# Graph attention on eight cores: the direct row sums as columns on later tiles, and features through five PSUM banks

## The chip, the cores and the metric

The kernel runs on the 8 cores of one Trainium2 chip. Each core makes 1024 of the 8192 output rows, with no exchange between cores. A core has five engines that run their own instruction streams: TensorE (PE, with its weight loads shown apart as PEld), VectorE (DVE), ScalarE (ACT), GpSimd (POOL) and SyncE (SP). The time of a run is that of its slowest core, in microseconds; lower is better.

## The reference

A graph attention layer, a residual and a layer norm, on N = 8192 nodes with 128 features:

```
h = x @ W
e = leaky_relu((h @ a_src)[:, None] + (h @ a_dst)[None, :], 0.2)
valid = (adj > 0) & (h.sum(1) != 0)[None, :]
att = softmax(where(valid, e, -1e9), 1), zero where not valid
attention = where(att >= 1e-4, att, 0) * valid.sum(1)   (rows with no att over 1e-4: zero)
out = layernorm(x + elu(h + attention @ h))
```

## The kernel before, in words

A core's 1024 rows are cut into three chunks of 384, 384 and 256 rows (the columns of a transposed tile); the 8192 nodes are 64 tiles of 128. The exponential of the leaky ReLU is factored: for tile j and chunk c the weights are `max(rho, b_j) * mask`, where rho belongs to the row and b, D and E to the node. So for each of the 64 tiles of a chunk

- DVE makes the weights (L866, a 128x384 float32 tile in q_sb); for tiles 19, 31, 43 and 55 of chunk 0 POOL does it (L554, L558); the 0/1 mask of four tiles is made first by DVE (L763) or, for units 9, 11, 13 and 14 of chunk 0, by ACT (L705), from the adjacency that POOL loads (L498);
- ACT makes the branch (L658): 0 or 1 in bfloat16, whether the weight came from rho or from b;
- PE adds up row statistics in one PSUM bank, with the mask (L1241) and the branch (L1249) as stationary operand and 4 or 7 columns moving.

Stage 0 of the program does this for the 64 tiles of chunk 0, and beside it the features: PE makes h four tiles at a time (L1165, 16 groups), ACT copies each group out of PSUM (L613), and POOL scales it (L536). Each engine's order is its program order, written out by loops: PE issues the statistics of tile j and, after tiles 2, 5, 8, ..., the next group of h; ACT copies group g ahead of the branch of tile 3g + 1. A group of h may be issued when the bank that it goes to has been copied, so PE runs three groups ahead of ACT (NHB = 3).

On 14 even tiles of chunk 0, the **direct** tiles, ACT makes no branch. There PE multiplies the float32 weights by D: D is the stationary operand (128x1) and the 384 weights move (L1256), into one row of a PSUM bank. At the end ACT copies that row (L717) and three small matmuls turn it into a column of the statistics (L1266).

Stage 0 ends when DVE can read the statistics (L884, row_sums). A chain follows: POOL works out the threshold tau (L575 to L589), DVE ends it (L895, L898), PE spreads it over partitions (L1282), ACT copies it (L666). Then the main loop runs over chunks: DVE or ACT and POOL zero the weights under the threshold (L877, L697, L545), PE multiplies them with D-scaled h (L1296, the products), and all engines make the next chunk's weights and statistics between.

Two small places also matter. DVE stops at tile 8 (L833) for the least of d, which PE turns from a column to a row (L1216); and `keep_busy` issues matmuls of ones on PE (L1143) before the input has arrived.

Of the kernel before, what the change touches and what calls it, by code (L numbers as in the profile page):

```python
# [13 lines left out]
def factored_attention(nc, flag, xT, x_own, adjT, W_a, out):  # L14
# [53 lines left out]
    OUT_AT = 3  # L68
    WARM = (7, 1, 1)


    DIRECT = tuple(range(26, 54, 2))
    DIRECT_COPY_AT, DIRECT_TURN_AT = 59, 62
    POOLED = (19, 31, 43, 55)
    POOL_LEAD = 5
    RHO_AT = 10
    SPREAD_AT = 8
# [3 lines left out]
    MASK_LEAD = 2  # L81
    GATE_AT = 40
    ACT_MASKED = (9, 11, 13, 14)
# [9 lines left out]
    ROWS = 32 * (QUADS - 1) + 3  # L93
    NHB = 3
    ALPHA, THR, EPS = 0.2, 1e-4, 1e-5
# [10 lines left out]
    with ctx:  # L106
# [31 lines left out]
        x_col = sb("x_col", [P, 2, NR])  # L138
        direct_row = sb("direct_row", [1, WIDTHS[0]])
        rho_col = sb("rho_col", [P, NR])  # L140
# [35 lines left out]
        o_ps = bank("o_ps")  # L176
        h_ps = [acc_ps[0], acc_ps[1], o_ps]
        s_ps, k_ps = rho_ps, tau_ps[0]
# [424 lines left out]
        def _(act):  # L603
# [13 lines left out]
            for g in range(NQ):  # L617
                act.wait_ge(rows_done, g + 1)
                nc.scalar.copy(sd_rows[:, g * 512:(g + 1) * 512], h_ps[g % NHB][0:ROWS, :])\
                  .then_inc(rows_copied, 1)  # L620
# [99 lines left out]
            made, shown = NT, 0  # L720
            for c in range(NC):
                for j in range(NT):
                    for g in range(made, weights_until(c, j - 1)):
                        branches(g // NT, g % NT)
                        if g == NT + TAU_COPY_AFTER - 1:
                            tau_copy(0)
                        if g == NT + RHO_AT:
# [31 lines left out]
        def _(dve):  # L759
# [6 lines left out]

            for bank in h_ps:
                nc.vector.memset(bank[:, :], 0.0).then_inc(banks_zeroed, 1)
# [216 lines left out]
            for c in range(NC):  # L985
                for j in range(NT):
# [12 lines left out]
                    if c + 1 < NC and j == ODD_AFTER[c + 1]:  # L999
                        odd_tau(c + 1)  # L1000
                    if j == GATE_AT:
                        row_gate(c)
# [19 lines left out]
            def plain_start():  # L1022

                nc.vector.tensor_scalar(d_low[:, :], valid[:, :], -1.0, BIG, ALU.add, ALU.mult)\
                  .then_inc(lowered, 1)
                dve.wait_ge(lowered, 1)
                nc.vector.tensor_tensor(d_low[:, :], d_low[:, :], d_col, ALU.add).then_inc(lowered, 1)
                dve.wait_ge(out_stored, 16 * (NC - 1))
                for g in range(NH):
                    dve.wait_ge(h_again, g + 1)  # L1030
                    group = h_ps[g % NHB][:, :].rearrange("p (t f) -> p t f", f=F)
# [106 lines left out]
        def _(pe):  # L1138
            def keep_busy(times):

                ones = ones_col[:, :].broadcast_to([P, P])
                for _ in range(times):
                    nc.tensor.matmul(rho_ps[0][:, 0:P], ones, ones, start=True, stop=True)  # L1143

            pe.wait_ge(ones_ready, 1)
            keep_busy(WARM[0])
# [4 lines left out]
            keep_busy(WARM[1])  # L1151
# [3 lines left out]
            keep_busy(WARM[2])  # L1155
            pe.wait_ge(Wa_copied, 1)

            def h_group(g):
                if g >= NHB:
                    pe.wait_ge(h_copied, g + 1 - NHB)  # L1160
                else:
                    pe.wait_ge(rows_copied, NQ)
                for t in range(HB):
                    j = g * HB + t
# [18 lines left out]

            pe.wait_ge(banks_zeroed, NHB)
            for g in range(NQ):
                if g >= NHB:
                    pe.wait_ge(rows_copied, g + 1 - NHB)
                for q in range(QUADS):
# [3 lines left out]
                    if b * 512 % XC == 0:  # L1192
                        pe.wait_ge(x_loaded[b * 512 // XC], 16)
                    last = nc.tensor.matmul(h_ps[g % NHB][32 * q:32 * q + 3, :], Wa[:, :],  # L1194
                                            xT_sb[:, b * 512:(b + 1) * 512], start=True, stop=True)
# [17 lines left out]
            spread_s(NRC[0], 4)  # L1213
            pe.wait_ge(least_ready, 1)
            pe.wait_ge(K_ready, 2)
            nc.tensor.transpose(k_ps[0:1, 0:P], d_least[:, :], ident[:, :]).then_inc(least_turned, 1)  # L1216

            def row_stats(c, j):
# [9 lines left out]
                if g == 0:  # L1228
# [4 lines left out]

                    pe.wait_ge(rho_link, 1)
                if j == 0 and c == 1:
                    pe.wait_ge(cols_copied, NQ + 1)
                if j == 0 and c == 2:
# [24 lines left out]
            def direct_turned():  # L1262

                pe.wait_ge(direct_copied, 1)
                for i in range(NRC[0]):
                    nc.tensor.matmul(stat_ps[0][:, SK * i + 7:SK * i + 8],  # L1266
                                     direct_row[:, i * P:(i + 1) * P], ones_col[0:1, :],
                                     start=False, stop=True, skip_group_check=True)

# [72 lines left out]
            def plain_start():  # L1342
                pe.wait_ge(out_ready, NR)
                pe.wait_ge(x_again, 16 * NX)
                for g in range(NH):
                    if g >= NHB:
                        pe.wait_ge(h_kept, g + 1 - NHB)
                    for t in range(HB):
                        j = g * HB + t
                        last = nc.tensor.matmul(h_ps[g % NHB][:, t * F:(t + 1) * F],  # L1350
                                                xT_sb[:, j * P:(j + 1) * P], W_sb[:, :],
# [91 lines left out]
```

## Time and profile before

| what | value |
|---|---|
| median of 3 runs | 224.76 us (224.64 to 225.99) |
| the profiled execution, its own time | 224.3 us |
| its span on the slowest core (core 3) | 222.4 us (221.1 to 222.4 over the cores) |
| busy: PE, DVE, ACT, POOL | 89%, 82%, 72%, 62% |
| PE's weight loads (PEld) | 59% |

The busy shares are averages over stages that differ: an engine that is the bound in one stage waits in another. The profile also gives the clock granted to PE, as a share of 2.4 GHz: 1.00 is 2.4 GHz, 0.50 is 1.2 GHz. A row of the timeline gives the start, the time from the first start to the last end, and the number of instructions; neighbours overlap, so that what a group of instructions costs is the distance from its start to the next start. A float32 matmul is two instructions, each with its own weight load.

### The profile page before, as it was taken

To read this page: it belongs to the slowest core of one execution; us is meant where nothing else is said; L and a number is where in the kernel's file an instruction comes from. 1 tells how busy PE (TensorE), PEld (TensorE's weight loads), DVE (VectorE), ACT (ScalarE), POOL (GpSimd) and SP (SyncE) were. 2 spreads that over 40 slices of the span, in tenths; PEclk is the share of its full clock that TensorE was granted. 3 is DMA by queue.
4 is the path that set the end of the run, shared out by engine and by line. 5 is a ranking of instruction groups with operands and counts; after the bars stand their busy time and mean duration, and the time that the engine had idled before them with its cause. 6 is when DMAs were issued, how large, how long until landed. Compare 5 with 4: busy or idle time off the path is not lost.

```text
span 222.4 us, 4638 instructions; the slowest of 8 cores (221.1 to 222.4 us)
## 1 busy us (share of the span) xinstructions
PE 197.2 (89%) x1635; PEld 132.1 (59%) x1635; DVE 182.4 (82%) x422; ACT 161.1 (72%) x326; POOL 137.8 (62%) x199
## 2 busy tenths in 40 slices
PE   8577939989997599999999999999999999999950
PEld 7015839856536446656566655666565657888830
DVE  2011999999992899999999499999999568999933
ACT  3121699999968889999999979999969917821010
POOL 2034397999751478888988876976938867920000
PEclk9999788999997559999999999999999999999995
DMA  6999999999699967755855414566600003000011
GB/s 139 323 281 191 157 153 154 144 140 154 88 146 146 153 115 126 126 85 96 141 97 94 83 24 88 94 97 94 97 1 1 0 4 94 1 0 3 35 41 32
DMA packets 6511, 22.47 MB, mean 101 GB/s; under 512 B 720, under 2 KB 1232, under 8 KB 6480
## 3 DMA queue, kind: packets, MB, share of 16 engines
q0 software_dynamic: 4608, 16.78, 48.9%
q1 hardware_dynamic: 1872, 5.31, 7.9%
q8 instruction: 15, 0.25, 0.5%
q14 instruction: 16, 0.13, 0.2%
HBM read 38.34 MB, written 0.52 MB: 175 GB/s over the span
## 4 chain that ended last, share of the span: by engine, by line
PE 64%; DVE 15%; DMA 6%; ACT 6%; POOL 3%; issue 3%; SPq 2%; DVEq 0%; ACTq 0%
PE acc_ps L1296 47%; DVE q_sb L866 8%; DMA q_sb<-in_xT 6%; PE stat_ps L1241 5%; PE tau_ps L1256 4%; PE stat_ps L1249 4%; DVE mask L763 3%; ACT branch L658 3%; POOL q_sb L545 3%; SPq L454 2%; PE acc_ps L1165 1%; ACT above L697 1%; DVE q_sb L877 1%; PE tau_ps L1203 1%; PE stat_ps L1266 1%
## 5 line engine op out<-in xcount | busy, mean ns | idle before, releaser
L1296 PE MATMUL acc_ps<-q_sb,hD 128*128 128x384 f32 (+1 forms) x384 | 123.4, 468 | 0.9 <-POOL q_sb L545 0.8
L658 ACT ACTIVATE branch<-q_sb,b_steep 128x384 bf16<-128x384 f32 (+1 forms) x178 | 94.5, 574 | 9.3 <-DVE q_sb L866 7.0
L545 POOL TENSOR_TENSOR q_sb<-q_sb,above 128x384 f32<-128x384 f32 (+1 forms) x94 | 83.7, 908 | 21.2 <-ACT above L697 19.4
L866 DVE SCALAR_TENSOR_TENSOR q_sb<-rho_ps,b_col,mask 128x384 f32<-128x384 f32 (+1 forms) x188 | 96.0, 560 | 0.1
L1296 PEld LDWEIGHTS acc_ps<-q_sb,hD 128*128 128x128 f32 x384 | 70.2, 192 | 34.3 <-POOL q_sb L545 9.5
L697 ACT ACTIVATE above<-tau_row,E_steep 128x384 bf16<-128x384 f32 (+1 forms) x94 | 54.6, 592 | 1.1 <-POOL q_sb L545 0.2
L1241 PEld LDWEIGHTS stat_ps<-mask_parts,mask 128*128 128x128 bf16 x512 | 29.0, 97 | 30.1 <-ACT branch L658 15.9
L1241 PE MATMUL stat_ps<-mask_parts,mask 128*128 128x4 bf16 (+1 forms) x512 | 32.1, 167 | 9.8 <-ACT branch L658 5.2
L877 DVE SCALAR_TENSOR_TENSOR q_sb<-tau_ps,E_even,q_sb 128x256 f32<-128x256 f32 (+1 forms) x70 | 32.9, 514 | 2.1 <-ACT tau_row L666 2.1
L498 POOL DMA_DIRECT2D mask<-in_adjT x32 | 20.0, 634 | 21.4 <-DMA q_sb<-in_xT 13.0
L1249 PE MATMUL stat_ps<-branch_parts,branch 128*128 128x7 bf16 x470 | 29.2, 167 | 0.0
L763 DVE TENSOR_SCALAR mask<-mask 128x1536 bf16<-128x1536 bf16 (+2 forms) x28 | 27.0, 965 | 0.1
L1249 PEld LDWEIGHTS stat_ps<-branch_parts,branch 128*128 128x128 bf16 x470 | 23.6, 96 | 0.0
L877 DVE SCALAR_TENSOR_TENSOR q_sb<-rho_ps,E_even,q_sb 128x384 f32<-128x384 f32 x28 | 16.6, 607 | 0.0
L536 POOL TENSOR_TENSOR hD<-hD,D_sb 128x512 f32<-128x512 f32 x14 | 15.3, 1108 | 0.2
L1165 PE MATMUL acc_ps<-W_a_sb,q_sb 128*128 128x128 f32 x88 | 14.2, 314 | 0.0
L1165 PEld LDWEIGHTS acc_ps<-W_a_sb,q_sb 128*128 128x128 f32 x88 | 12.5, 222 | 1.4 <-issue 1.3
L777 DVE COPY cols<-stat_ps 128x12 f32<-128x12 f32 x8 | 0.8, 162 | 13.3 <-PE stat_ps L1180 13.3
L1256 PE MATMUL tau_ps<-q_sb,D_sb 128*1 128x384 f32 x28 | 11.3, 484 | 0.0
L673 ACT COPY oT<-acc_ps 128x384 f32<-128x384 f32 (+1 forms) x3 | 1.3, 437 | 11.1 <-PE acc_ps L1296 11.1
L1194 PE MATMUL acc_ps<-q_sb,Wa 128*3 128x512 f32 x20 | 5.1, 592 | 3.9 <-DMA q_sb<-in_xT 3.8
L884 DVE TENSOR_REDUCE sums<-stat_ps 128x3 f32<-128x9 f32 (+1 forms) x3 | 0.5, 167 | 9.7 <-PE stat_ps L1249 9.7
(130 smaller groups left out, 120.3 us busy)
## 6 DMA issues: line engine op xcount, KB each, us to landing
mask<-in_adjT POOLq DMA_DIRECT2D x16, 384.0 KB, 8.0
mask<-in_adjT POOLq DMA_DIRECT2D x8, 768.0 KB, 7.4
q_sb<-in_xT SPq DMA_DIRECT2D x8, 512.0 KB, 9.3
mask<-in_adjT POOLq DMA_DIRECT2D x8, 512.0 KB, 5.7
q_sb<-in_x_own SPq DMA_DIRECT2D x1, 512.0 KB, 3.7
out_dram<-q_sb SPq DMA_DIRECT2D x2, 192.0 KB, 2.1
out_dram<-q_sb SPq DMA_DIRECT2D x1, 128.0 KB, 2.6
W_a_sb<-in_W_a SPq DMA_DIRECT2D x1, 65.0 KB, 2.3
```

Source lines behind the costliest of these rows:

```text
L498: pool.dma_start(mask_unit(n), adjT[c][n - UNIT0[c]]).then_inc(adj_loaded[slot(n)], 16)
L545: nc.gpsimd.tensor_tensor(place, place, above[:, m % NB, 0:WIDTHS[c]], ALU.mult)\
L658: nc.scalar.activation(branch[:, n % NV, 0:WIDTHS[c]], weights_of(c, j)[0], ACT.Sigmoid, bias=b_steep[:, j:j + 1], scale=STEEP).then_inc(b ...
L697: nc.scalar.activation(above[:, m % NB, 0:WIDTHS[c]], tau_row[:, c % 2, 0:WIDTHS[c]], ACT.Sigmoid, bias=E_steep[:, j:j + 1], scale=-STEEPER)\
L763: nc.vector.tensor_scalar(mask_unit(n), mask_unit(n), 0.0, None, ALU.is_gt)\
L866: nc.vector.scalar_tensor_tensor(out=place, in0=rho_ps[c % 2][:, 0:WIDTHS[c]], scalar=b_col[:, j:j + 1], in1=mask_of(c, j), op0=ALU.max, o ...
L877: nc.vector.scalar_tensor_tensor(out=place, in0=tau_ps[c % 2][:, 0:WIDTHS[c]], scalar=E_even[:, j:j + 1], in1=place, op0=ALU.is_le, op1=AL ...
L1165: last = nc.tensor.matmul(h_ps[g % NHB][:, t * F:(t + 1) * F], xT_sb[:, j * P:(j + 1) * P], W_sb[:, :], start=True, stop=True)
L1241: last = nc.tensor.matmul(stat[:, SK * i + 3:SK * i + (4 if direct else 7)], m[:, i * P:(i + 1) * P], mask_parts[:, j, 3:4 if direct else ...
L1249: last = nc.tensor.matmul(stat[:, SK * i:SK * i + 7], branch[:, at, i * P:(i + 1) * P], branch_parts[:, j, :], start=False, stop=(j == NT ...
L1256: last_direct = nc.tensor.matmul(k_ps[0:1, 0:WIDTHS[0]], D_sb[:, j, :], weights_of(c, j)[0], start=(j == DIRECT[0]), stop=(j == DIRECT[-1]))
L1296: nc.tensor.matmul(acc_ps[c % 2][:, 0:WIDTHS[c]], hD[:, j, :], weights_of(c, j)[0], start=(j == 0), stop=(j == NT - 1)).then_inc(mm_done, 1)
```

## The change

- The direct tiles are 34, 36, ..., 60 instead of 26, 28, ..., 52.
- A direct sum is made as columns: for each of the three 128-row parts of the chunk the float32 weights (128x128) are the stationary operand and D (128x1) moves, straight into the column of the statistics. The row of PSUM, ACT's copy of it and the turning matmuls go.
- h goes through five banks instead of three: the two more are a statistics bank and a rho bank that chunk 1 needs later. So ACT's copy of rho for chunk 1 moves from tile 10 to tile 46, behind the last copy of h, and the statistics of chunk 1 wait for that copy.
- After the first five groups of h PE issues ten matmuls of ones (128x128, float32), and only then turns the least of d.
- The two small operations of row_gate are issued at tiles 40, 62 and 30 of the chunks' loops instead of 40 in each. (The three banks of the first rows and the four of the fallback path, which this data does not take, get names of their own.)

```
-    DIRECT = tuple(range(26, 54, 2))
-    DIRECT_COPY_AT, DIRECT_TURN_AT = 59, 62
+    WARM_START = 10
+    DIRECT = tuple(range(34, 62, 2))
-    RHO_AT = 10
+    RHO_AT = (46, 10)
-    GATE_AT = 40
+    GATE_AT = (40, 62, 30)
-    NHB = 3
+    NRB, NPB, NHB = 3, 4, 5
...
-        h_ps = [acc_ps[0], acc_ps[1], o_ps]
+        h_ps = [acc_ps[0], acc_ps[1], o_ps, stat_ps[1], rho_ps[1]]
+        rows_ps = h_ps[:NRB]
...
             def rho_copy(c):
                 act.wait_ge(rho_rows_ready, 1)
+                if c == 1:
+                    act.wait_ge(h_copied, NH)
...
-                if j == DIRECT_COPY_AT:
-                    act.wait_ge(direct_done, 1)
-                    nc.scalar.copy(direct_row[:, :], k_ps[0:1, 0:WIDTHS[0]]).then_inc(direct_copied, 1)
-                if j == RHO_AT:
+                if j == RHO_AT[0]:
                     rho_copy(1)
...
-            pe.wait_ge(least_ready, 1)
-            pe.wait_ge(K_ready, 2)
-            nc.tensor.transpose(k_ps[0:1, 0:P], d_least[:, :], ident[:, :]).then_inc(least_turned, 1)
...
-                    if j == DIRECT[0]:
-                        pe.wait_ge(span_link, 2)
-                    last_direct = nc.tensor.matmul(k_ps[0:1, 0:WIDTHS[0]], D_sb[:, j, :], weights_of(c, j)[0],
-                                                   start=(j == DIRECT[0]), stop=(j == DIRECT[-1]))
-                    if j == DIRECT[-1]:
-                        last_direct.then_inc(direct_done, 1)
+                    for i in range(NRC[c]):
+                        last = nc.tensor.matmul(stat[:, SK * i + 7:SK * i + 8],
+                                                weights_of(c, j)[0][:, i * P:(i + 1) * P], D_sb[:, j, :],
+                                                start=False, stop=(j == DIRECT[-1]), skip_group_check=True)
                 last.then_inc(stat_done, 1)
...
             for g in range(NHB):
                 h_group(g)
+            pe.wait_ge(K_ready, 2)
+            keep_busy(k_ps, WARM_START)
+            pe.wait_ge(least_ready, 1)
+            nc.tensor.transpose(k_ps[0:1, 0:P], d_least[:, :], ident[:, :]).then_inc(least_turned, 1)
             for j in range(NT):
-                if j == DIRECT_TURN_AT:
-                    direct_turned()
                 row_stats(0, j)
```

On PE, from the last spreading of s to the statistics of tile 0, in the kernel before:

```order
L1173 MATMUL rho_ps<-ident,cols 128x128 x4
L1216 MATMUL tau_ps<-ident,d_least 1x128
L1165 MATMUL acc_ps<-W_a_sb,q_sb 128x128 x8
L1165 MATMUL o_ps<-W_a_sb,q_sb 128x128 x4
L1241 MATMUL stat_ps<-mask_parts,mask 128x4 x3
```

and in the changed kernel:

```order
L1172 MATMUL rho_ps<-ident,cols 128x128 x4
L1164 MATMUL acc_ps<-W_a_sb,q_sb 128x128 x8
L1164 MATMUL o_ps<-W_a_sb,q_sb 128x128 x4
L1164 MATMUL stat_ps<-W_a_sb,q_sb 128x128 x4
L1164 MATMUL rho_ps<-W_a_sb,q_sb 128x128 x4
L1140 MATMUL tau_ps<-ones_col 128x128 x10
L1297 MATMUL tau_ps<-ident,d_least 1x128
L1236 MATMUL stat_ps<-mask_parts,mask 128x4 x3
```

Eight more matmuls of h and ten of ones now stand ahead of the turned d_least and of the first statistics.

On PE, among the direct tiles, in the kernel before (a direct tile has a mask of 128x1; L1165 is a group of h):

```order
L1241 MATMUL stat_ps<-mask_parts,mask 128x1 x3
L1256 MATMUL tau_ps<-q_sb,D_sb 1x384
L1241 MATMUL stat_ps<-mask_parts,mask 128x4 x3
L1249 MATMUL stat_ps<-branch_parts,branch 128x7 x3
L1165 MATMUL acc_ps<-W_a_sb,q_sb 128x128 x4
L1241 MATMUL stat_ps<-mask_parts,mask 128x1 x3
L1256 MATMUL tau_ps<-q_sb,D_sb 1x384
```

and in the changed kernel, from the last group of h (behind tile 32) on:

```order
L1164 MATMUL acc_ps<-W_a_sb,q_sb 128x128 x4
L1236 MATMUL stat_ps<-mask_parts,mask 128x4 x3
L1244 MATMUL stat_ps<-branch_parts,branch 128x7 x3
L1236 MATMUL stat_ps<-mask_parts,mask 128x1 x3
L1249 MATMUL stat_ps<-D_sb,q_sb 128x1 x3
L1236 MATMUL stat_ps<-mask_parts,mask 128x4 x3
L1244 MATMUL stat_ps<-branch_parts,branch 128x7 x3
```

The one matmul of 384 columns became three of one column, and behind tile 32 no group of h stands between the direct tiles any more: from there to the products every matmul of stage 0 has 1, 4 or 7 columns.

On ACT, around the last copies of h (L613) and the masks that ACT makes (L705), in the kernel before:

```order
L705 ACTIVATE mask<-mask,edge_col 128x1536
L658 ACTIVATE branch<-q_sb,b_steep 128x384
L613 COPY hD<-acc_ps 128x512
L658 ACTIVATE branch<-q_sb,b_steep 128x384
L705 ACTIVATE mask<-mask,edge_col 128x1536
L658 ACTIVATE branch<-q_sb,b_steep 128x384 x9
L717 COPY direct_row<-tau_ps 1x384
```

and in the changed kernel (L611 is the copy of h, L647 that of rho):

```order
L705 ACTIVATE mask<-mask,edge_col 128x1536
L658 ACTIVATE branch<-q_sb,b_steep 128x384
L611 COPY hD<-acc_ps 128x512
L647 COPY rho_ps<-rho_row 128x384
L658 ACTIVATE branch<-q_sb,b_steep 128x384
L705 ACTIVATE mask<-mask,edge_col 128x1536
L658 ACTIVATE branch<-q_sb,b_steep 128x384 x16
```

The branches that ACT no longer makes are those of later tiles, so more branches stand ahead of these masks than before.

## Rows read from the trace of the kernel before

**Rows 1.** Page, 40 equal slices of 5.56 us: the clock granted to PE, in tenths.

```profile
PEclk9999788999997559999999999999999999999995
```

**Rows 2.** Timeline, stage 0: a branched and a direct tile; the last direct tile.

```profile
62.07 0.23 PE L1241 MATMUL stat_ps<-mask_parts,mask 128*128 128x4 bf16 x3
...
62.24 0.21 PE L1241 MATMUL stat_ps<-mask_parts,mask 128*128 128x1 bf16 x3
62.38 0.81 PE L1256 MATMUL tau_ps<-q_sb,D_sb 128*1 128x384 f32 x2
63.12 0.23 PE L1241 MATMUL stat_ps<-mask_parts,mask 128*128 128x4 bf16 x3
...
65.52 0.81 PE L1256 MATMUL tau_ps<-q_sb,D_sb 128*1 128x384 f32 x2
```

**Rows 3.** Timeline, from the end of stage 0 to the products.

```profile
70.32 1.44 PE L1266 MATMUL stat_ps<-ones_col,direct_row 1*128 1x1 f32 x6
71.69 0.24 PE L1241 MATMUL stat_ps<-mask_parts,mask 128*128 128x4 bf16 x3
72.21 0.17 DVE L884 TENSOR_REDUCE sums<-stat_ps 128x3 f32<-128x9 f32 x1 [3.97 <-PE stat_ps L1249]
75.54 0.90 PE L1282 MATMUL tau_ps<-ident,tau_sb 128*128 128x128 f32 x3
77.73 5.74 PE L1296 MATMUL acc_ps<-q_sb,hD 128*128 128x384 f32 x8
```

**Rows 4.** Timeline, before stage 0: float32 weights of 128x128 under three columns.

```profile
19.42 1.86 PEld L1203 LDWEIGHTS tau_ps<-Wa,q_sb 128*128 128x128 f32 x16
```

**Rows 5.** Busy time by stretch, core 3; behind POOL stand PEclk, DMA share and GB/s.

```profile
20.00:21.00 1.00, 1.00 (x11) 1.00 (x11) 0.00 (x0) 0.00 (x0) 0.00 (x0) 1.00 1.17 209
22.00:23.00 1.00, 1.00 (x5) 1.00 (x6) 0.54 (x4) 0.00 (x0) 0.00 (x0) 0.50 1.06 160
...
67.00:68.00 1.00, 0.61 (x12) 0.43 (x12) 0.96 (x2) 1.00 (x3) 0.61 (x1) 1.00 0.63 92
...
70.00:71.00 1.00, 0.93 (x10) 0.92 (x10) 0.00 (x0) 1.00 (x4) 0.00 (x0) 0.50 1.07 178
...
40.00:42.00 2.00, 1.80 (x34) 1.68 (x33) 2.00 (x4) 2.00 (x5) 2.00 (x3) 1.00 1.03 137
```

**Rows 6.** The same, cores 4 and 6, in turn.

```profile
19.00:20.00 1.00, 1.00 (x11) 1.00 (x11) 0.23 (x2) 0.00 (x0) 0.95 (x2) 1.00 1.03 172
...
21.00:22.00 1.00, 0.80 (x4) 0.80 (x5) 0.43 (x2) 0.00 (x0) 0.00 (x0) 0.50 1.23 178
...
23.00:24.00 1.00, 0.88 (x6) 0.70 (x5) 0.96 (x6) 1.00 (x4) 0.24 (x1) 0.67 0.97 104
```

**Rows 7.** Timeline, ACT in stage 0: first branch, three branches with a copy, a mask.

```profile
28.10 0.62 ACT L658 ACTIVATE branch<-q_sb,b_steep 128x384 bf16<-128x384 f32 x1
...
39.51 1.65 ACT L658 ACTIVATE branch<-q_sb,b_steep 128x384 bf16<-128x384 f32 x3
...
41.05 0.59 ACT L613 COPY hD<-acc_ps 128x512 f32<-128x512 f32 x1
...
41.51 1.65 ACT L658 ACTIVATE branch<-q_sb,b_steep 128x384 bf16<-128x384 f32 x3
...
47.64 1.57 ACT L705 ACTIVATE mask<-mask,edge_col 128x1536 bf16<-128x1536 bf16 x1
...
49.12 0.61 ACT L658 ACTIVATE branch<-q_sb,b_steep 128x384 bf16<-128x384 f32 x1
```

**Rows 8.** Timeline, PE: a group of h, a tile's statistics ahead of it.

```profile
37.63 0.97 PEld L1165 LDWEIGHTS acc_ps<-W_a_sb,q_sb 128*128 128x128 f32 x8
```

**Rows 9.** Timeline, DVE: the stop at tile 8, and what ends stage 0.

```profile
31.68 0.27 DVE L833 TENSOR_REDUCE span<-tau_ps 1x1 f32<-1x128 f32 x1
...
67.62 0.62 DVE L866 SCALAR_TENSOR_TENSOR q_sb<-rho_ps,b_col,mask 128x384 f32<-128x384 f32 x1
```

**Rows 10.** Busy time by stretch, core 3, in the main loop.

```profile
100.00:110.00 10.00, 9.78 (x96) 5.85 (x95) 10.00 (x19) 10.00 (x21) 8.89 (x10) 1.00 0.76 129
```

More of the change, by code:

```diff
@@ L138, in factored_attention @@
         x_col = sb("x_col", [P, 2, NR])
-        direct_row = sb("direct_row", [1, WIDTHS[0]])
         rho_col = sb("rho_col", [P, NR])
@@ L235, in factored_attention @@
         stat_done = sem("stat_done")
-        direct_done = sem("direct_done")
-        direct_copied = sem("direct_copied")
         sums_ready = sem("sums_ready")
@@ L618, in _ @@
                 act.wait_ge(rows_done, g + 1)
-                nc.scalar.copy(sd_rows[:, g * 512:(g + 1) * 512], h_ps[g % NHB][0:ROWS, :])\
+                nc.scalar.copy(sd_rows[:, g * 512:(g + 1) * 512], rows_ps[g % NRB][0:ROWS, :])\
                   .then_inc(rows_copied, 1)
@@ L726, in _ @@
                             tau_copy(0)
-                        if g == NT + RHO_AT:
+                        if g == NT + RHO_AT[1]:
                             rho_copy(2)
@@ L764, in masks @@
                   .then_inc(mask_done, 1)
-            for bank in h_ps:
+            for bank in rows_ps:
                 nc.vector.memset(bank[:, :], 0.0).then_inc(banks_zeroed, 1)
@@ L1000, in _ @@
                         odd_tau(c + 1)
-                    if j == GATE_AT:
+                    if j == GATE_AT[c]:
                         row_gate(c)
@@ L1030, in plain_start @@
                     dve.wait_ge(h_again, g + 1)
-                    group = h_ps[g % NHB][:, :].rearrange("p (t f) -> p t f", f=F)
+                    group = h_ps[g % NPB][:, :].rearrange("p (t f) -> p t f", f=F)
                     if (g + 1) * HB <= NR:
@@ L1138, in _, with keep_busy @@
         def _(pe):
-            def keep_busy(times):
+            def keep_busy(bank, times):
                 ones = ones_col[:, :].broadcast_to([P, P])
                 for _ in range(times):
-                    nc.tensor.matmul(rho_ps[0][:, 0:P], ones, ones, start=True, stop=True)
+                    nc.tensor.matmul(bank[:, P:2 * P], ones, ones, start=True, stop=True)
             pe.wait_ge(ones_ready, 1)
-            keep_busy(WARM[0])
+            keep_busy(rho_ps[0], WARM[0])
             pe.wait_ge(consts_ready, 3)
@@ L1150, in _ @@
             nc.tensor.transpose(k_ps[:, 0:P], W_sb[:, :], ident[:, :]).then_inc(WT_done, 1)
-            keep_busy(WARM[1])
+            keep_busy(rho_ps[0], WARM[1])
             pe.wait_ge(WT_copied, 1)
@@ L1154, in _ @@
               .then_inc(Wa_done, 1)
-            keep_busy(WARM[2])
+            keep_busy(rho_ps[0], WARM[2])
             pe.wait_ge(Wa_copied, 1)
@@ L1162, in h_group @@
                     pe.wait_ge(rows_copied, NQ)
+                if h_ps[g % NHB] is rho_ps[1] and g < NHB:
+                    pe.wait_ge(rho_link, 2)
                 for t in range(HB):
@@ L1182, in turn_rows @@
                 last.then_inc(cols_done, 1)
-            pe.wait_ge(banks_zeroed, NHB)
+            pe.wait_ge(banks_zeroed, NRB)
             for g in range(NQ):
-                if g >= NHB:
-                    pe.wait_ge(rows_copied, g + 1 - NHB)
+                if g >= NRB:
+                    pe.wait_ge(rows_copied, g + 1 - NRB)
                 for q in range(QUADS):
@@ L1193, in _ @@
                         pe.wait_ge(x_loaded[b * 512 // XC], 16)
-                    last = nc.tensor.matmul(h_ps[g % NHB][32 * q:32 * q + 3, :], Wa[:, :],
+                    last = nc.tensor.matmul(rows_ps[g % NRB][32 * q:32 * q + 3, :], Wa[:, :],
                                             xT_sb[:, b * 512:(b + 1) * 512], start=True, stop=True)
@@ L1232, in row_stats @@
                     pe.wait_ge(E_split, 5)
-                    pe.wait_ge(rho_link, 1)
+                    pe.wait_ge(rho_link, 2)
                 if j == 0 and c == 1:
-                    pe.wait_ge(cols_copied, NQ + 1)
+                    pe.wait_ge(h_copied, NH)
                 if j == 0 and c == 2:
@@ L1252, in row_stats @@
                 else:
-                    if j == DIRECT[0]:
-                        pe.wait_ge(span_link, 2)
-                    last_direct = nc.tensor.matmul(k_ps[0:1, 0:WIDTHS[0]], D_sb[:, j, :], weights_of(c, j)[0],
-                                                   start=(j == DIRECT[0]), stop=(j == DIRECT[-1]))
-                    if j == DIRECT[-1]:
-                        last_direct.then_inc(direct_done, 1)
-                last.then_inc(stat_done, 1)
[L1262 to L1268, printed above, removed]
+                    for i in range(NRC[c]):
+                        last = nc.tensor.matmul(stat[:, SK * i + 7:SK * i + 8],
+                                                weights_of(c, j)[0][:, i * P:(i + 1) * P], D_sb[:, j, :],
+                                                start=False, stop=(j == DIRECT[-1]), skip_group_check=True)
+                last.then_inc(stat_done, 1)
             def tau_to_all(c):
@@ L1345, in plain_start @@
                 for g in range(NH):
-                    if g >= NHB:
-                        pe.wait_ge(h_kept, g + 1 - NHB)
+                    if g >= NPB:
+                        pe.wait_ge(h_kept, g + 1 - NPB)
                     for t in range(HB):
                         j = g * HB + t
-                        last = nc.tensor.matmul(h_ps[g % NHB][:, t * F:(t + 1) * F],
+                        last = nc.tensor.matmul(h_ps[g % NPB][:, t * F:(t + 1) * F],
                                                 xT_sb[:, j * P:(j + 1) * P], W_sb[:, :],
```

## The prediction, made before the changed kernel had run

> **What bounds the kernel now.** I read the page's clock line first [rows 1]: PE's granted clock dips around 22 us, around 33 us and from 70 to 83 us. The busy time by stretch of the main loop comes next [rows 10]: PE 9.78, ACT 10.00 and DVE 10.00 of 10 us, at clock 1.00. That loop is balanced, so it passes on whatever its start gains or loses, and nothing in the change makes it shorter. The timeline between the stages [rows 3] shows what sets that start. DVE sits idle for 3.97 us until PE's statistics of chunk 0 are complete, reads them at 72.21, and the chain over POOL, DVE, PE and ACT leads to the first product at 77.73, 5.5 us later. So the change is worth what it does to one moment, the end of PE's statistics in stage 0 (72.1).
>
> The last weights that DVE makes before that moment start at 67.62 [rows 9], 0.6 us each: DVE was done at 68.2. PE was late for two reasons. Among its direct tiles it needs 0.17 us for a branched tile, 0.14 for a direct tile's mask and 0.74 for the direct sum, 1.05 for a pair [rows 2]; the groups of h stood between these. And the turning of the direct row at the end took 1.37 us (70.32 to 71.69) [rows 3].
>
> **The price of a direct tile, after.** The new form loads three float32 weight tiles of 128x128 per direct tile and moves one column under each. The trace has this form before stage 0: eight such matmuls (three columns each) are 16 loads in 1.86 us, 0.23 a matmul, at clock 1.00 [rows 4, 5]. So a direct sum costs 3 x 0.23 = 0.70 at 2.4 GHz, hardly less than the 0.74 of now, and a pair 0.17 + 0.14 + 0.70 = 1.01. At 1.2 GHz the nearest rows are the three turning matmuls: they load 128 columns each, too, and took 1.37 us at clock 0.50 [rows 3, 5]. So 1.30 to 1.37, where twice 0.70 is the upper bound and 0.70 the lower; I take 1.34, and 1.65 for a pair (the bfloat16 statistics hardly change: three take 0.23 at clock 1.00 and 0.24 at 0.50 [rows 2, 3]).
>
> The Trainium skill ("TensorE: Matmul & The Clock Gate", section LDWEIGHTS) gives a weight load a time by its columns alone, 107 ns for 128, whatever clock the gate grants; the loads of this trace take 116 ns at 2.4 GHz and 228 at 1.2, so the measurement decides. By that rule a pair would cost 0.95 us at either clock, and the sum would come out as in the first rival.
>
> **Which clock.** What PE did before its clock fell is in the trace. Between 67 and 70 us it had only statistics of 4 and 7 columns, and fell to 0.50 by 70, 3.5 us behind the last direct matmul of 384 columns (65.52 + 0.74 = 66.3) [rows 2, 5]. The fall at 22 us speaks to the new form itself: from 19.42 to 21.3 PE did nothing but float32 weight loads under three columns, its busy share and that of its loads were both 1.00 from 20 to 21, and yet the clock was 0.50 from 22 on [rows 4, 5]. Core 4 was as busy from 19 to 20 and stood at 0.50 from 21; core 6 fell within 23 to 24 [rows 6]. In 40 to 42, where a group of h (1.0 us, 128 columns) stands among the statistics, it held 1.00 [rows 5, 8]. So the new direct tiles look to the clock like the loads at 20 us, and in the new order no longer column stands behind the group of h after tile 32.
>
> **When.** ACT's pace dates that group. ACT starts its branches at 28.10; three branches and a copy take 2.00, a branch 0.51, a copy 0.46, a mask 1.48 [rows 7]. Through tile 31 ACT has 32 branches, 11 copies and one mask: 16.4 + 5.1 + 1.5 = 23.0, plus about 0.5 of waiting for DVE at tile 26, where ACT catches up: 51.6. Tile 32 ends at 52.1, and the last h follows on PE from 52.3 to 53.3 (a group is 1.0 [rows 8]). 3.5 us later, at 56.8, I expect the fall (between 55 and 59, as it comes at other moments on other cores).
>
> **The sum.** Through tile 37 ACT has 36 branches, 13 copies and two masks: 18.5 + 6.0 + 3.0 + 0.5 of waiting = 28.0, so 56.1. PE, which waits for that branch, starts the pair of tiles 38 and 39 at 56.25, at 2.4 GHz (1.0). The 11 pairs up to tile 61 then run at 1.65: 18.2. Tiles 62 and 63 are 0.3. Sum 56.25 + 1.0 + 18.2 + 0.3 = 75.75, against 72.1: **3.6 us later**. ACT and DVE don't add to it: ACT's rest through tile 63 (12 branches, 3 copies of h and one of rho, two masks) is 6.2 + 1.8 + 3.0 = 11.0, to 67.1 plus waits; DVE's end was 68.2.
>
> What else the edits do, at nothing. The copy of direct_row (0.45 or less on ACT) and the turning matmuls go, but they are the end that the 72.1 already holds. Two groups of h and 20 instructions of ones move into PE's gap ahead of the first statistics: 2.0 + 20 x 0.12 = 4.4 us [rows 8] into a gap of 4 us, so PE starts its statistics up to 0.6 late, and DVE, which stops for the turned d_least at 31.68 [rows 9], waits 0 to 0.6 longer. ACT's ring of eight branches and, later, PE's lateness cover both. The clock no longer falls at 32, which cost nothing: ACT was 2.00 of 2 busy in 40 to 42 all the same [rows 5]. POOL's loads wait for PE's statistics and come later by up to 4 us, but for chunk 1, which is as late itself. row_gate and the copy of rho move among work that waits for nobody: nothing, or 0.2 us either way.
>
> Behind the moment the chain of 5.5 us already ran at 0.50 [rows 3, 5], so it stays. The profiled execution becomes 224.3 + 3.6 = 227.9; its median of three stands 0.46 above it, within the runs' spread, and I forecast **228.1 us**. The bounds: with a fall at 59 three pairs run at 2.4 GHz, to 59.3, and nine at 1.6 follow, so 74.0 and +1.9; with a fall at 55 all twelve run at up to 1.71, so 77.1 and +5.0: 226.2 to 229.3, and 229.8 on the scale of the median.
>
> **Rivals.** *Weight loads hold the clock.* PE is as busy with them as with anything. (The Trainium skill, "TensorE: Matmul & The Clock Gate", Part 1, ties the clock to how busy PE has been lately, which read plainly is this rival; at 20 us the trace does not agree, with PE busy 1.00 and 0.50 granted after it.) Then the pairs stay at 1.01 and ACT decides: tile 49 stands behind the masks of units 13 and 14, at 56.1 + 6 branches 3.1 + 4 copies 1.8 + 2 masks 3.0 = 64.0, and PE needs 6 pairs and two tiles from there, 6.4: 70.5, 1.6 us earlier, and spreading tau takes half its 0.90 [rows 3]. That is 222.2, at best 221.5 if the products start at 2.4 GHz as well. For it: a stretch of direct tiles is longer than that at 20 us. Against it: three cores' rows [rows 5, 6]. 16%, and this is the end on the other side: it decides if the clock does not fall before about 68 us, when only two or three pairs are left and their 0.64 us more each is no more than the 1.6 gained.
>
> *The fall comes late or costs little.* At 61 to 64 us PE is still held by ACT, and the pairs from tile 46 or 50 on run at 1.65: 60.7 + 8 x 1.65 + 0.3 = 74.2, or 64.1 + 6 x 1.65 + 0.3 = 74.3, so +2.1. Or the fall comes as forecast, but a load under one column costs less than the far rows say, a pair 1.35, halfway between the bounds: 56.25 + 12 x 1.35 + 0.3 = 72.75, so +0.6. 225.0 to 226.9, 20%: within what can be told from no change.
>
> *DVE becomes the bound* through its stop at tile 8 and the mask of unit 14, which ACT now makes at 63.4 where DVE wanted it near 62: its end moves from 68.2 to 70.4 at most, still ahead of PE at 75.7. It only matters together with the first rival, and is in its 222.2.
>
> **How the numbers follow.** Forecast 64%, first rival 16%, second 20%. The range is 224.4 to 229.8: it leaves out the first rival and some 4% beyond the ends. About 1% (2.2 us) is what this kernel's runs can tell from no change: faster 0.16, same 0.20, slower 0.64.
>
> **What would show it.** The granted clock by stretch: 0.50 from 55 to 59 us on until after the products start. The direct loads (q_sb as weights) near 0.22 us apart, pairs of 1.6. DVE's wait ahead of row_sums 7 us instead of 4, ended by PE's direct sums or last statistics near 75.7. ACT idle from 68. Wrong if the clock reads 1.00 from 60 to 70, or if the last statistics end before 72.

## The result: 1.8% slower, and the profile of the changed kernel

| kernel | device time, us | ratio to the kernel before |
|---|---|---|
| before (runs of this comparison) | 225.09, 224.64 to 225.99 | 1 |
| changed | 229.72, 227.85 to 231.04 | 1.018, 95% interval 1.013 to 1.0235 |

The changed kernel is slower, clear of noise; whether by more than 2% the interval leaves open. Ratios are formed here from executions in which neither half of the chip ran at a lower granted clock and which lie within 1.5% of the kernel's fastest. The forecast was 228.1 us in 224.4 to 229.8. The profiled execution took 227.85 us with a span of 226.1 on core 0, against 224.3 and 222.4 before. From DVE's read of the sums to the end the two traces are alike (150.2 us on core 3 before, 149.7 on core 0 after); the difference arises in stage 0.

First the page. Its clock line and its groups for the new direct sums (busy us, mean ns of one):

```profile
PEclk9799799766555557999999999999999999999995
...
L1249 PE MATMUL stat_ps<-D_sb,q_sb 128*128 128x1 f32 x84 | 19.9, 352 | 0.0
L1249 PEld LDWEIGHTS stat_ps<-D_sb,q_sb 128*128 128x128 f32 x84 | 19.0, 326 | 0.0
```

A slice is 5.65 us. Where the line of before shows nines from 39 to 67 us and a dip to 5 behind them [rows 1], this one sinks to 7 and 6 from the eighth slice on (40 us) and stands at half clock from the eleventh to the fifteenth (56 to 85 us). The 42 column matmuls appear as 84 passes with a load each. They occupy 19.9 us of PE, nearly all of it loads: 19.9 / 14 = 1.42 us a direct tile as the row counts it, or 1.28 from the start of one to the next instruction.

The timeline shows both prices. The first five rows are core 7, where the clock was still high at the first two direct tiles; the others are core 0, the slowest.

```profile
53.95 0.81 PE L1249 MATMUL stat_ps<-D_sb,q_sb 128*128 128x1 f32 x6
54.62 0.21 PE L1236 MATMUL stat_ps<-mask_parts,mask 128*128 128x4 bf16 x3
56.52 0.23 PE L1236 MATMUL stat_ps<-mask_parts,mask 128*128 128x4 bf16 x3 [0.87 <-ACT branch L658]
...
58.17 1.42 PE L1249 MATMUL stat_ps<-D_sb,q_sb 128*128 128x1 f32 x6
59.69 1.42 PE L1249 MATMUL stat_ps<-D_sb,q_sb 128*128 128x1 f32 x6
...
52.71 1.86 PE L1164 MATMUL acc_ps<-W_a_sb,q_sb 128*128 128x128 f32 x8
54.66 1.42 PE L1249 MATMUL stat_ps<-D_sb,q_sb 128*128 128x1 f32 x6
55.94 0.22 PE L1236 MATMUL stat_ps<-mask_parts,mask 128*128 128x4 bf16 x3
74.42 1.42 PE L1249 MATMUL stat_ps<-D_sb,q_sb 128*128 128x1 f32 x6
76.36 0.17 DVE L881 TENSOR_REDUCE sums<-stat_ps 128x3 f32<-128x9 f32 x1 [6.11 <-PE stat_ps L1244]
79.69 0.90 PE L1266 MATMUL tau_ps<-ident,tau_sb 128*128 128x128 f32 x3
81.86 2.60 PE L1280 MATMUL acc_ps<-q_sb,hD 128*128 128x384 f32 x3
```

Hot (clock 1.00), a column sum is 0.67 us (53.95 to 54.62); cold (0.50), 1.28 (54.66 to 55.94), and a pair of tiles 1.52 (58.17 to 59.69). On core 0 the sum of tile 34 starts at 54.66 and that of tile 60 at 74.42: 13 x 1.52 = 19.76, to the hundredth, so PE never waits in between. DVE reads the sums at 76.36, having waited 6.11 us for PE, and the first product follows 5.5 us later (81.86). In the kernel before the same moments were 72.21, 3.97 of waiting, and 77.73 [rows 3]. Over the eight cores the read of the sums moved from 71.25 to 72.27 us before (median of the cores 71.9) to 73.78 to 76.36 (median 75.0): **3.2 us later**.

Busy time by stretch on core 0 of the changed kernel (behind POOL stand PEclk, DMA share, GB/s):

```profile
40.00:42.00 2.00, 1.71 (x26) 1.40 (x23) 2.00 (x5) 1.38 (x4) 1.84 (x2) 1.00 1.13 174
...
44.00:46.00 2.00, 2.00 (x26) 1.94 (x25) 2.00 (x3) 2.00 (x6) 1.03 (x1) 0.50 1.04 162
...
60.00:76.00 16.00, 16.00 (x165) 16.00 (x166) 8.54 (x16) 9.02 (x16) 4.99 (x7) 0.50 0.71 109
```

From 60 to 76 us PE and its loads are busy all the time at clock 0.50, while ACT and DVE are busy for little over half of it. The second row is one that I had not expected: a low spell while groups of h still stood among the statistics.

### The profile page after: what moved, and what is told of

Its sections match the earlier page's. It is cut to its first block, busy times and chain, and to the rows that moved or that the text cites. A ratio compares the mean times of both kernels' runs of the same rounds, so it can differ in the third digit from the quotient of the medians.

```text
span 226.1 us, 4778 instructions; the slowest of 8 cores (223.7 to 226.1 us)
## 1 busy us (share of the span) xinstructions
PE 207.0 (92%) x1705; PEld 150.6 (67%) x1705; DVE 186.0 (82%) x422; ACT 160.3 (71%) x325; POOL 137.6 (61%) x199
## 4 chain that ended last, share of the span: by engine, by line
PE 59%; DVE 17%; DMA 9%; ACT 5%; POOL 4%; issue 3%; SPq 1%; DVEq 0%; ACTq 0%
PE acc_ps L1280 42%; DVE q_sb L863 10%; PE stat_ps L1249 8%; DMA q_sb<-in_xT 5%; DVE mask L760 4%; PE stat_ps L1236 4%; DMA mask<-in_adjT 4%; POOL q_sb L543 4%; PE stat_ps L1244 3%; ACT branch L658 2%; ACT above L697 2%; SPq L452 1%; DVE q_sb L874 1%; PE acc_ps L1164 1%; POOL mask L496 1%
## 5 line engine op out<-in xcount | busy, mean ns | idle before, releaser
L1280 PEld LDWEIGHTS acc_ps<-q_sb,hD 128*128 128x128 f32 x384 | 70.2, 192 | 34.3 <-POOL q_sb L543 9.7
L697 ACT ACTIVATE above<-tau_row,E_steep 128x384 bf16<-128x384 f32 (+1 forms) x94 | 53.9, 585 | 1.1 <-POOL q_sb L543 0.2
L1236 PEld LDWEIGHTS stat_ps<-mask_parts,mask 128*128 128x128 bf16 x512 | 32.0, 104 | 18.2 <-ACT branch L658 6.9
L496 POOL DMA_DIRECT2D mask<-in_adjT x32 | 20.6, 652 | 26.1 <-DMA q_sb<-in_xT 14.1
L760 DVE TENSOR_SCALAR mask<-mask 128x1536 bf16<-128x1536 bf16 (+2 forms) x28 | 27.8, 991 | 0.1
L1249 PE MATMUL stat_ps<-D_sb,q_sb 128*128 128x1 f32 x84 | 19.9, 352 | 0.0
L1249 PEld LDWEIGHTS stat_ps<-D_sb,q_sb 128*128 128x128 f32 x84 | 19.0, 326 | 0.0
L1164 PE MATMUL acc_ps<-W_a_sb,q_sb 128*128 128x128 f32 x56 | 10.3, 347 | 0.0
L1164 PEld LDWEIGHTS acc_ps<-W_a_sb,q_sb 128*128 128x128 f32 x56 | 9.3, 253 | 0.0
L1193 PE MATMUL acc_ps<-q_sb,Wa 128*3 128x512 f32 x20 | 6.5, 736 | 2.5 <-DMA q_sb<-in_xT 2.2
```

The costliest lines, as they stand in the source:

```text
L496: pool.dma_start(mask_unit(n), adjT[c][n - UNIT0[c]]).then_inc(adj_loaded[slot(n)], 16)
L697: nc.scalar.activation(above[:, m % NB, 0:WIDTHS[c]], tau_row[:, c % 2, 0:WIDTHS[c]], ACT.Sigmoid, bias=E_steep[:, j:j + 1], scale=-STEEPER)\
L760: nc.vector.tensor_scalar(mask_unit(n), mask_unit(n), 0.0, None, ALU.is_gt)\
L1236: last = nc.tensor.matmul(stat[:, SK * i + 3:SK * i + (4 if direct else 7)], m[:, i * P:(i + 1) * P], mask_parts[:, j, 3:4 if direct else ...
L1249: last = nc.tensor.matmul(stat[:, SK * i + 7:SK * i + 8], weights_of(c, j)[0][:, i * P:(i + 1) * P], D_sb[:, j, :], start=False, stop=(j = ...
L1280: nc.tensor.matmul(acc_ps[c % 2][:, 0:WIDTHS[c]], hD[:, j, :], weights_of(c, j)[0], start=(j == 0), stop=(j == NT - 1)).then_inc(mm_done, 1)
```

## The experiments

The theory: a float32 weight load under one column takes its time by the clock (0.11 us a load at 2.4 GHz, 0.21 at 1.2). With the 384-column matmuls gone, the clock falls, and 14 direct tiles then cost twice. Rivals: the move to later tiles, the five banks, the ones or the gates cause the loss; or a column matmul costs 1.28 us in this place for another reason than the clock.

### Rows on the late tiles

All of the change but the column form: the direct sums are a row of 384 columns again, on tiles 34 to 60.

```diff
-                    for i in range(NRC[c]):
-                        last = nc.tensor.matmul(stat[:, SK * i + 7:SK * i + 8],
-                                                weights_of(c, j)[0][:, i * P:(i + 1) * P], D_sb[:, j, :], ...)
+                    last_direct = nc.tensor.matmul(k_ps[0:1, 0:WIDTHS[0]], D_sb[:, j, :], weights_of(c, j)[0], ...)
...
+    DIRECT_COPY_AT, DIRECT_TURN_AT = 63, 63
```

> The changed kernel with one part undone: the direct sums are rows again (D as weights, 384 columns moving), still on tiles 34 to 60, with five banks and the ones; ACT copies the row behind tile 63 and PE turns it ahead of tile 63's statistics. Clock theory (weight loads under one column let the clock fall, and then cost double): the clock stays at 1.00 from 53 to 70 us, a pair of tiles costs 1.05, and the statistics end near 64.0 + 6 x 1.05 + 0.3 + 0.45 + 0.7 = 71.8, so 0.985 to 1.00 of before. Rival (the later tiles are what hurts: more branches ahead of ACT's masks of units 13 and 14, DVE waits for them, PE behind them): the statistics still end after 75, 1.015 or more of before.

Measured: ratio 1.0087 (1.0044 to 1.0131). In the profiled execution the sums were read at 71.05 to 72.17 us, as before, and the stretches of its core 3 are these:

```profile
60.00:64.00 4.00, 3.79 (x37) 1.20 (x36) 2.11 (x5) 3.91 (x7) 2.50 (x4) 1.00 0.76 109
64.00:68.00 4.00, 4.00 (x44) 1.44 (x44) 4.00 (x9) 3.08 (x7) 2.02 (x3) 1.00 0.96 164
```

PE is as busy as in the changed kernel, but only about a third of the time with loads, and the clock is 1.00. So in the profiled execution the clock goes with the column form, not with the place of the tiles. A row among these tiles has two prices as well; core 3 came to its first one at clock 0.50:

```profile
54.73 1.44 PE L1257 MATMUL tau_ps<-q_sb,D_sb 128*1 128x384 f32 x2
56.11 0.24 PE L1243 MATMUL stat_ps<-mask_parts,mask 128*128 128x4 bf16 x3
...
57.68 0.81 PE L1257 MATMUL tau_ps<-q_sb,D_sb 128*1 128x384 f32 x2
58.42 0.23 PE L1243 MATMUL stat_ps<-mask_parts,mask 128*128 128x4 bf16 x3
```

That is 1.38 us cold and 0.74 hot, so a column sum is the cheaper of the two at either clock. The timed runs lie 0.9% above the kernel before, between the two expectations, although the profiled one (223.87, the fastest of the five in the ratio) does not; the plain medians, 225.91 and 224.68, give 0.5%. So roughly a third to a half of the 1.8% of the timed runs is not put down to the column form by this run; why is left open.

### Columns on the early tiles, and nothing else

The kernel before with the column form alone: three banks, no ones, tiles 26 to 52; the copy and turning of the direct row are gone.

```diff
-                    last_direct = nc.tensor.matmul(k_ps[0:1, 0:WIDTHS[0]], D_sb[:, j, :], weights_of(c, j)[0], ...)
+                    for i in range(NRC[c]):
+                        last = nc.tensor.matmul(stat[:, SK * i + 7:SK * i + 8],
+                                                weights_of(c, j)[0][:, i * P:(i + 1) * P], D_sb[:, j, :], ...)
```

> The kernel before with one part of the change alone: direct sums as columns, on tiles 26 to 52, three banks, no ones. Clock theory: the last group of h stands behind tile 38 (58 to 59 us), so the clock falls near 62 and only some four pairs run at 1.52 instead of 1.05 (+1.9), nine pairs at 0.90 save 1.3 and the turning saves 1.4: 0.99 to 1.00 of before. Rival (later tiles are what hurts, columns are a gain): about 2.5 us faster, 0.985 to 0.99, with the clock no lower than before up to 66 us.

Measured: ratio 1.0345 (1.0235 to 1.0455), sums read at 74.45 to 79.28 us. Both expectations missed: I had taken the groups of h between these tiles to hold the clock. It fell for good at 49 to 54 us on every core. PE's timeline on core 2:

```profile
48.00 0.81 PE L1247 MATMUL stat_ps<-D_sb,q_sb 128*128 128x1 f32 x6
...
49.67 2.05 PE L1158 MATMUL acc_ps<-W_a_sb,q_sb 128*128 128x128 f32 x8
...
51.64 1.42 PE L1247 MATMUL stat_ps<-D_sb,q_sb 128*128 128x1 f32 x6
...
62.79 2.05 PE L1158 MATMUL acc_ps<-W_a_sb,q_sb 128*128 128x128 f32 x8
```

One column sum is still hot at 48.00. The group of h at 49.67 is already at half speed (2.05 us; at clock 1.00 the same row reads 1.14, as at 52.74 on core 7 of the changed kernel), and from then on cold groups and cold sums share PE. The column form alone is enough for a loss.

### Rows on the early tiles, with all the rest

The changed kernel with rows on 26 to 52 (five banks, ones, gates and the moved copy of rho stay): the first diff, with `DIRECT = tuple(range(26, 54, 2))`, copy at 59, turn at 62.

> The changed kernel with the direct sums as rows on tiles 26 to 52 again: what is left of the change is the five banks, the ones in PE's gap, the moved copy of rho and the gates. Both theories: PE has its last group of h at tile 32 instead of 38, the clock stays up over 32 us; the statistics end between 70 and 72, 0.985 to 1.00 of before. If it were slower, the loss would lie in the banks or the ones (DVE's stop at tile 8).

Measured: ratio 1.0023 (0.9977 to 1.0069), sums read at 69.1 to 73.4. That is a little above the 0.985 to 1.00 expected. With rows, the banks, ones and gates together cost and bring nothing beyond 0.7%. But the low spell of the changed kernel is here too: on seven of eight cores the clock fell at 40.3 to 46.3 us and was back at 46.3 to 51.1. So the columns are not what starts that spell.

### One direct sum

The changed kernel computes only the first direct tile's sums and leaves out the other thirteen.

```diff
+                    if j == DIRECT[0]:
                         for i in range(NRC[c]):
                             last = nc.tensor.matmul(stat[:, SK * i + 7:SK * i + 8], ...)
```

> The changed kernel without the direct sums of 13 of the 14 direct tiles (their share of the row sums is left out; masks, weights and everything else stay), so without their weight loads. Clock theory (loads at half clock hold PE back): the statistics end where ACT or DVE end, 68 to 71 us, 0.975 to 0.99 of before, though the clock falls as early as in the changed kernel or earlier. Rival (ACT's masks and the later tiles hurt, not the loads): the statistics end after 74 all the same.

Measured: ratio 0.994 (0.9889 to 0.9991). The stretch and DVE's last work of stage 0, core 7:

```profile
60.00:64.00 4.00, 1.14 (x27) 0.95 (x27) 3.86 (x8) 3.91 (x7) 2.68 (x4) 0.50 0.57 102
...
70.97 0.62 DVE L863 SCALAR_TENSOR_TENSOR q_sb<-rho_ps,b_col,mask 128x384 f32<-128x384 f32 x1
71.50 0.16 DVE L881 TENSOR_REDUCE sums<-stat_ps 128x3 f32<-128x9 f32 x1
```

The clock is low here too, but PE is busy for 1.14 of 4 us, and DVE reads the sums behind its own work with no wait in brackets (68.5 to 71.5 us over the cores). So in this kernel the low clock costs nothing measurable where PE has slack; 13 column sums at 1.28 are what makes it cost. The gain, 0.6%, is a little less than I had expected: with hardly a direct sum left to wait for there is little more to win in this order. The clock fell for good at 47.6 to 58.2 us on the eight cores, with neither the rows nor the loads of 13 tiles in place: the fall does not need the loads.

### Columns with long columns beside them

Behind each direct tile of the changed kernel stands one matmul of ones under 512 columns, whose result nobody reads.

```diff
+                if direct:
+                    ...
+                    nc.tensor.matmul(k_ps[:, :], ones_col[:, :].broadcast_to([P, P]),
+                                     ones_col[:, :].broadcast_to([P, 512]), start=True, stop=True)
```

> The changed kernel with one matmul of ones under 512 columns (result not used) behind each direct tile's column sums; one such matmul should take about 0.9 us at 2.4 GHz, as ten of 128 columns took 2.40. Clock theory: the long columns keep the granted clock at 1.00 through the direct tiles, a direct sum then costs about 0.67 us instead of 1.28, and a pair 0.9 + 0.9 = 1.8 instead of 1.52. From the pair that starts at about 53 fourteen pairs end near 78 to 79, 3 us behind the changed kernel: ratio 1.025 to 1.04. The rival, that a column matmul in this place takes 1.28 us for another reason than the clock (its operands, its place behind the mask), gives pairs of 1.52 + 0.9 = 2.4 at clock 1.00; and if the ones do not hold the clock, pairs of 1.52 + 1.8 = 3.3 at clock 0.50: statistics then end at 87 or later, ratio above 1.06.

Measured: 254.75 to 265.27 us, against 224.47 before. But the eight cores of one execution split into two groups. On cores 1, 2, 3, 4 and 6 the clock stayed at 1.00 through the direct tiles, the sums were read at 79.3 to 80.8, and the spans are 229.4 to 230.6. On cores 0, 5 and 7 it fell at 50 to 53, the sums were read at 102.9 to 103.3, and the spans are 252.9 to 253.3. The high cores came to their first column sum, at 53.1 to 54.6, at clock 1.00; the low ones, at 54.7 to 55.1, at 0.50. In the main loop (from 120 us) cores of both groups run at clock 1.00 again. No ratio is given, since the executions differ in how many cores fell. Two timelines and stretches, core 1 first, core 0 second:

```profile
59.14 0.81 PE L1250 MATMUL stat_ps<-D_sb,q_sb 128*128 128x1 f32 x6
59.81 1.11 PE L1258 MATMUL tau_ps<-ones_col 128*128 128x512 f32 x2
60.98 0.81 PE L1250 MATMUL stat_ps<-D_sb,q_sb 128*128 128x1 f32 x6
79.82 0.17 DVE L882 TENSOR_REDUCE sums<-stat_ps 128x3 f32<-128x9 f32 x1 [9.26 <-PE stat_ps L1245]
60.00:64.00 4.00, 4.00 (x35) 2.63 (x35) 2.32 (x5) 3.91 (x7) 2.17 (x3) 1.00 0.81 126
...
58.50 1.42 PE L1250 MATMUL stat_ps<-D_sb,q_sb 128*128 128x1 f32 x6
59.78 2.05 PE L1258 MATMUL tau_ps<-ones_col 128*128 128x512 f32 x2
61.91 1.42 PE L1250 MATMUL stat_ps<-D_sb,q_sb 128*128 128x1 f32 x6
103.29 0.17 DVE L882 TENSOR_REDUCE sums<-stat_ps 128x3 f32<-128x9 f32 x1 [29.46 <-PE stat_ps L1245]
60.00:64.00 4.00, 4.00 (x18) 2.45 (x19) 2.52 (x5) 3.91 (x6) 0.00 (x0) 0.50 0.00 0
```

The same instruction in the same program order takes 0.67 us (59.14 to 59.81) at 1.00 and 1.28 (58.50 to 59.78) at 0.50; a pair with its ones takes 1.84 and 3.41. The sums come 23.5 us apart on cores 1 and 0, and so do the spans (229.8 and 253.3). The rival of another reason is out. And the five high cores make all the loads of the changed kernel with the long columns added: on them the clock stays. The Trainium skill ("TensorE: Matmul & The Clock Gate", section LDWEIGHTS) gives a load a time by its columns, 107 ns for 128. Six loads by it would be 0.64 us, an estimate; the hot core's 0.67 agrees within 5%, and the cold core's 1.28 is twice as much.

### Without the ten matmuls of ones

`WARM_START = 0` in the changed kernel.

> The changed kernel without the ten matmuls of ones. PE then idles about 2 us ahead of its statistics, and the clock may fall near 32 to 35 us as it does in the kernel before. Main theory: that costs nothing, because ACT paces PE there, and the end of the statistics is set by the cold pairs from 53 us on: row_sums at 73.5 to 76.5 as with the ones, ratio 1.013 to 1.024. Rival: the ones shift when the later fall comes (a clock that starts low comes back at about 39 and then stays up longer, or falls for good at once): row_sums 2 us earlier or later, ratio below 1.01 or above 1.028.

Measured: 228.17 and 230.31 us against 224.47 before (1.016 and 1.026; too few runs for an interval), sums read at 74.2 to 78.65. The clock falls at 30 to 34.5 and is back at 37.5 to 40.5, as in the kernel before, and falls again at 48 to 52 (on six cores for good; two came back once more at 54 and fell for good at 57 to 58). The ones moved an early low spell; no run shows that they were worth anything, and two runs can't exclude some tenths.

### Rows on the middle tiles

A version that might beat both: the first diff with `DIRECT = tuple(range(30, 58, 2))`, copy at 60, turn at 62.

> The changed kernel with the direct sums as a row again (384 columns under one weight tile), on tiles 30 to 56, copied at tile 60 and turned at 62; five banks, ones and gates as in the changed kernel. Clock theory: the long columns hold the clock to about 69 us, PE keeps up with ACT, and the statistics end at 69.5 to 71.5, 0.5 to 2 us ahead of the kernel before: ratio 0.99 to 1.00. Rival (places of the direct tiles matter by themselves): between the two row variants tried on 26 to 52 and on 34 to 60, ratio 1.002 to 1.009.

Measured: ratio 0.9969 (0.9931 to 1.0007), where the clock theory had put it and below the rival's range. It can't be told from the kernel before, though it is better than the changed one. In the profiled execution (227.52 us, not in the ratio) seven cores read the sums at 69.25 to 72.08. Core 3 read them at 75.61, but it was late from the start: its first branch came at 31.35 us, on the others at 26.85 to 28.25. Its clock was 0.50 from 48.6 to 58.8, ahead of its first row (56.17) and through two of them.

### Columns on the early tiles, with all the rest

The changed kernel with `DIRECT = tuple(range(26, 54, 2))` and nothing else.

> The changed kernel with its column sums on tiles 26 to 52 instead of 34 to 60; five banks, ones, gates and the moved copy of rho stay. It tells whether the column form on early tiles lost 3.45% because of the place (groups of h and cold column sums then share PE) or because of the three banks that it ran with. Theory of the place: clock at 0.50 for good from about 49 to 54 us, groups of h at 1.85 instead of 1.0 us beside column sums of 1.28, row_sums at 75 to 79, ratio 1.025 to 1.045, worse than the changed kernel's 1.018. Theory of the banks: with five banks the groups of h run ahead of ACT and nothing of theirs is left behind the direct tiles, row_sums at 73 to 76, ratio 1.01 to 1.02.

Measured: 229.49 and 230.95 us against 225.76 (1.017 and 1.023; no interval). By the time that is about the upper end of the banks theory; the reads of the sums, 74.8 to 77.8 us on seven cores, are those of the place theory. Two runs settle neither, nor how much of the 3.45% the rest of the change (banks, ones, gates and the copy of rho) takes away. The profile says more. On core 0 the clock fell for good at 46 us, on core 5 it was at 1.00 from 47 to 57.5, so that eight of the fourteen column sums ran hot. DVE's read of the sums, core 0 and core 5:

```profile
77.82 0.17 DVE L881 TENSOR_REDUCE sums<-stat_ps 128x3 f32<-128x9 f32 x1 [5.22 <-PE stat_ps L1244]
70.08 0.17 DVE L881 TENSOR_REDUCE sums<-stat_ps 128x3 f32<-128x9 f32 x1 [1.89 <-PE stat_ps L1244]
```

The spans are 227.7 and 220.1. Core 5 is ahead of every core of the kernel before at this moment (71.25 at the earliest). So the column form did no harm on the one core where its clock was high.

This kernel and the one with rows on the early tiles differ in the column form alone. Half-microsecond stretches of core 0, rows first, columns second:

```profile
44.00:44.50 0.50, 0.50 (x4) 0.50 (x4) 0.50 (x2) 0.50 (x2) 0.50 (x1) 0.50 0.67 86
47.50:48.00 0.50, 0.50 (x7) 0.50 (x6) 0.50 (x2) 0.50 (x2) 0.50 (x2) 1.00 1.15 154
54.00:54.50 0.50, 0.50 (x11) 0.32 (x11) 0.50 (x2) 0.50 (x2) 0.50 (x1) 1.00 1.09 111
...
47.50:48.00 0.50, 0.50 (x4) 0.50 (x4) 0.50 (x2) 0.50 (x2) 0.50 (x2) 0.50 1.20 236
54.00:54.50 0.50, 0.50 (x7) 0.50 (x4) 0.50 (x2) 0.50 (x2) 0.00 (x0) 0.50 0.84 141
```

With rows the clock fell near 44 us and was back by 47.5. With columns it fell at 45.7 and stayed at 0.50 to 86.6; cores 1, 2 and 6 did the same from 42.2 to 44.2 on. The sums were read at 69.1 to 73.4 us with rows, and at 74.8 to 77.8 on seven cores with columns.

## Why the prediction was right in its mechanism, and where it was off

- **What decides.** The time follows the end of PE's statistics in stage 0, as forecast: 71.9 to 75.0 (medians of the cores), the chain of 5.5 us behind it unchanged, 3.55 us more in the profiled execution where 3.6 was forecast. That it came so near is luck, as the next points show.
- **The price of a column sum.** Forecast 0.70 hot and 1.34 cold; it is 0.67 and 1.28. A pair is 0.90 and 1.52, not 1.01 and 1.65. The 0.14 that a direct tile's mask took in front of a row [rows 2] is 0.08 in front of a column sum, and my 1.34 from the turning matmuls [rows 3] was 0.06 too high for the sum. Over 11 cold pairs this overstated the loss by 11 x 0.13 = 1.4 us.
- **The clock's final fall.** Forecast at 56.8, between 55 and 59. It fell at 56.5 to 58.6 on seven cores, and at 52.9 on core 0, the slowest, where all direct tiles ran cold. On core 3, and on core 7, PE was held by ACT until 56.4 to 56.5 just ahead of tile 38 (I had 56.25), and with the fall at 56.5 core 3 had no hot pair from there on, where I had counted one.
- **What failed: that groups of h hold the clock.** I read the full clock at 40 to 42 us [rows 5] as held by the groups of h. In the changed kernel it fell at 40 to 45 us on every core with those groups still there, and came back at 46.5 to 55.2; cores 4, 5 and 6 fell a second time in between. So PE came to its first direct tile late on some cores (55.45 on core 1, against 53.95 on core 7). This took back part of the 1.4 us above, and on core 0, where the clock never came back for a direct tile, more than all of it (76.36 against the 75.75 forecast). Errors of opposite signs are why +3.6 was so near.
- **The median.** I put it 0.2 us above the profiled execution; it is 1.9 above. The end of stage 0 now hangs on the moment at which each core's clock falls, and the time is that of the slowest of eight. The slowest spans of the other three runs are 227.4, 228.3 and 229.2. The range held it by 0.08 us: as a number, that is luck. The spread over cores and executions is the term that I had not put in. It is seen in one profile (reads 2.6 us apart, 1.0 before); that the clock made it in the other three runs too is argued, not shown.
- **At nothing.** The ones and groups of h ahead of stage 0: DVE stopped at 31.57 (31.68 before [rows 9]), no delay, where I allowed up to 0.6. The mask of unit 14 came at 63.9 (forecast 63.4), DVE waited 1.68 us for it and was done at 70.2 (forecast 70.4), ahead of PE. ACT was not idle from 68: it waited 2.46 us for POOL's weights of tile 55, which stood behind a load that had waited 3.19 us for PE, and ended at 71.6. (My count of ACT's rest behind tile 37 was also two branches short, 14 and not 12, 1.0 us.) Nobody waited for that. DVE's last wait, forecast at 7 us, was 6.11 on core 0 and 4.2 to 4.9 on the others.
- **The rivals.** Weight loads that hold the clock: out, since PE and its loads were busy for 16 of 16 us at 0.50. The Trainium skill ("TensorE: Matmul & The Clock Gate", Part 1) sets the clock by how busy PE has been recently; read plainly, this trace does not agree. A late fall: its 74.2 was met on two cores (73.78 and 74.15), but there too the clock had fallen by 58.0, not at 61 to 64, and the slowest core sets the time. Its other form was a pair at 1.35; the measured 1.52 lies near the middle between that and my 1.65. DVE as the bound: only where 13 of the 14 direct sums were taken out.

## What to carry to other kernels

Read a matmul that trades moving columns for weight loads at the lower of the clock's two levels, and ask what else on PE will keep the clock up once the long columns are gone; here the trade cost 0.67 against 0.74 us at 2.4 GHz and 1.28 against 1.38 at 1.2, and it was the clock that went. Where a program's end is that of the slowest of eight cores and a clock's fall comes at another moment on each, forecast the median from the late cores, not from the one that was profiled.

## What the hardware showed that I had not expected

- The same work ran at either level, as the cores came to it. With the ones of 512 columns beside the column sums, five cores came at 1.00 and stayed there for over 25 us; three came at 0.50 and stayed there for over 50 us. With rows of 384 columns the clock came back while they ran: on late tiles, core 3, a row took 1.44 us at 54.73 and 0.81 at 57.68. That the rows brought it back is not shown: on cores 1 and 2 of that run it was back at 53.9 and 54.2, just ahead of their first rows.
- Groups of h of 128 columns neither held the clock nor brought it back reliably: they stood among the statistics at 40 to 50 us in the kernel before (1.00 on all cores from 40.5 on) and in the changed one (low spells of 3.4 to 10.3 us in all on every core). With rows on the early tiles and the ones the spell was there too; without the ones it came at 30 to 34 us. What decides was not settled.
- bfloat16 loads under 4 or 7 columns hardly notice the clock: three start 0.07 to 0.10 us before the next three at either level, while a float32 load of 128 columns doubles from 0.11 to 0.21.
